# An attention and routed-expert kernel: a second pair of PSUM banks in the first and last unit, and the modulation products moved into the lead tiles

**Trace summary.** How to read it: one execution, slowest core, us unless ns; L and a number is a source line. 1 busy time by engine, 2 the same in 40 slices (tenths; PEclk the granted TensorE clock), 3 DMA queues, 4 the chain that set the end, 5 groups by cost and what they waited for, 6 DMA issues and landing times. The chain is left out here.

```text
span 767.3 us, 21196 instructions
## 1 busy us (share of the span) xinstructions
PE 667.8 (87%) x7438; PEld 424.3 (55%) x7438; DVE 591.8 (77%) x1183; ACT 518.3 (68%) x1061; POOL 481.4 (63%) x635
## 2 busy tenths in 40 slices
PE   6766989989999998999989887674999999999993
PEld 5332434445454554545545443454787878788772
DVE  6677888988989888898888865457677777777774
ACT  2434989889998989989889888632444444444441
POOL 3522576888888898888888778823153544444331
PEclk8897999999999999999999999965999999999997
DMA  8103423234544545535434345358566651323000
GB/s 266 42 8 54 134 80 116 91 132 127 146 135 125 154 131 135 149 97 139 138 124 129 117 153 156 117 226 347 182 200 209 193 162 51 103 73 101 22 20 0
DMA packets 61363, 97.49 MB, mean 127 GB/s; under 512 B 8404, under 2 KB 42317, under 8 KB 60752
## 3 DMA queue, kind: packets, MB, share of 16 engines
q1 hardware_dynamic: 56272, 79.36, 34.0%
q0 software_dynamic: 4992, 16.79, 6.9%
HBM read 69.47 MB, written 34.51 MB: 136 GB/s over the span
## 5 line engine op out<-in xcount | busy, mean ns | idle before, releaser
L1189 DVE TENSOR_REDUCE q_aug<-ps_max 128x2 f16<-128x768 f32 (+2 forms) x192 | 200.6, 1045 | 19.4 <-PE ps_max L677 19.4
L974 ACT ACTIVATE prob<-ps_sc 128x1024 f32<-128x1024 f32 (+1 forms) x192 | 170.0, 885 | 33.7 <-PE ps_sc L704 32.9
L1529 PE MATMUL ps_h<-tok_t,w_all 128*128 128x128 f16 x1872 | 156.2, 220 | 0.5 <-DVE tok_t L1704 0.3
L1529 PEld LDWEIGHTS ps_h<-tok_t,w_all 128*128 x1872 | 131.1, 98 | 41.3 <-issue 1.8
L1599 ACT ACTIVATE hid<-ps_h,b_t 128x128 f32<-128x128 f32 x312 | 89.2, 368 | 95.5 <-PE ps_h L1529 95.5
L1446 POOL DMA_INDIRECT slot_mem<-row_dram,token x39 | 55.4, 1420 | 121.1 <-DVE y L1739 100.8
L440 POOL TENSOR_SCALAR_AFFINE_SELECT prob<-prob 128x512 f32<-128x512 f32 x128 | 85.1, 665 | 55.3 <-ACT prob L974 53.9
L1542 PE MATMUL ps_y<-w_all,hid_parts 128*128 x312 | 118.0, 379 | 2.0 <-DVE hid_parts L1714 1.9
L717 PE MATMUL ps_pv<-prob,v_sb 128*32 128x512 f32 (+3 forms) x1024 | 89.0, 442 | 0.6 <-POOL prob L440 0.5
L488 POOL TENSOR_TENSOR halves<-raw,halves 128x512 f16<-128x512 f32 x64 | 74.5, 1165 | 22.8 <-ACT raw L988 22.8
L1544 PE MATMUL ps_y<-w_all,hid_parts 128*128 x312 | 85.1, 273 | 0.0
(11 more groups left out here) (265 smaller groups left out, 1366.6 us busy)
## 6 DMA issues: line engine op xcount, KB each, us to landing
raw<-w SPq DMA_DIRECT2D x64, 256.0 KB, 3.0
w_dram<-halves SPq DMA_DIRECT2D x64, 256.0 KB, 3.2
w_all<-w_dram SPq DMA_DIRECT2D x20, 512.0 KB, 4.8
row_dram<-rows SPq DMA_DIRECT2D x32, 256.0 KB, 3.3
w_all<-w_dram SPq DMA_DIRECT2D x3, 2048.0 KB, 13.2
mod_rows<-mods_dram SPq DMA_DIRECT2D x16, 256.0 KB, 7.2
row_dram<-mods_dram SPq DMA_DIRECT2D x32, 128.0 KB, 4.7
xs<-x SPq DMA_DIRECT2D x24, 128.0 KB, 3.1
```

The lines of the kernel that those rows point to most:

```text
L974: nc.scalar.activation(p_kb[:, :, first * L:(first + n) * L], ps_sc[:, :, 0:n * L], ACT.Exp, scale=SCALE).then_inc(exp_done, 1)
L1189: nc.vector.tensor_reduce(dst, ps_max[:, :, 0:n * L].rearrange("p j (m l) -> p j m l", m=n), AX.X, ALU.max).then_inc(max_done, 1)
L1529: last = mm(o, w[:, :, k, f, :][:, bass.ds(e, 1), :].rearrange("p e m -> p (e m)"), tok_t[:, j % 2, piece, k, :], start=(n == 0 and f % HF ...
```

**Starting point.**

- time, median of 3 runs: 772.94 us (771.0 to 773.09)
- profiled execution, first to last instruction: 767.3 us
- PE (TensorE) / DVE (VectorE) busy: 667.8 / 591.8 us
- ACT (ScalarE) / POOL (GpSimd) busy: 518.3 / 481.4 us
- mean granted TensorE clock: 0.961 of full

**Reference program.**

```python
mod = (silu(c) @ wmod).reshape(8, 6, 1, -1)
sa, ca, ga, sb, cb, gb = (mod[:, i] for i in range(6))
ga = (2 * (ga >= 0) - 1) * maximum(abs(ga), 0.25)      # gb in the same way
gb = (2 * (gb >= 0) - 1) * maximum(abs(gb), 0.25)
h = layernorm(x) * (1 + ca) + sa
x = x + ga * attention(h)        # causal softmax(rope(Q) rope(K)^T / 4) V, then Wo, with biases
h = layernorm(x) * (1 + cb) + sb
x = x + gb * ffn(h)              # argmax of softmax(h @ switch_w + b) picks w1, gelu, w2; times its probability
```

**Modification.** Unit 0's maxima alternate between `ps_max` and `ps_sc`, and unit 31's scores between `ps_sc` and `ps_max`; TensorE's waits follow. The raw products are issued in lead tiles 1 (gates) and 3 (scale and shift) into `ps_nd`, ahead of the transposes of the tile before, and ScalarE copies them out in tiles 2 and 4. The gate operations on VectorE stand one or two at a time after each maximum of unit 1.

```diff
+        def max_banks(V, s):
+            return ps_sc if V == 0 and s % 2 else ps_max
+        def score_banks(U, s):
+            return ps_max if U == NU - 1 and s % 2 else ps_sc
 ...
# SyncE
-            sp.wait_ge(mods_kept, 1)
+            sp.wait_ge(mods_kept, 2)
             sp.wait_ge(gates_done, 1)
             sp.dma_start(mods_dram.rearrange("g b d -> b g d"), mod_r).then_inc(gates_saved, 16)
 ...
# TensorE, max_scores(V, s)
-                ge(pe, max_done, NSHOT * V + s)
+                if V == 0 and s == 1:
+                    pe.wait_ge(qt_kept, LEAD - 1)
+                    pe.wait_ge(kt_kept, LEAD - 1)
+                ge(pe, max_done, NSHOT * V + s - (V == 0))
+                ps = max_banks(V, s)
 ...
# TensorE, scores(U, s)
                 if s == 0:
                     pe.wait_ge(shift_kept, 2 * U + 2)
+                elif U < NU - 1:
+                    pe.wait_ge(exp_done, NSHOT * U + s)
+                elif s == 1:
+                    pe.wait_ge(max_done, NSHOT * NU)
                 else:
-                    pe.wait_ge(exp_done, NSHOT * U + s)
+                    pe.wait_ge(exp_done, NSHOT * U + s - 1)
+                ps = score_banks(U, s)
 ...
# TensorE, lead tiles
+                if T == 1:
+                    pe.wait_ge(mod_kept, 2)
+                    pe.wait_ge(mod_rest_loaded, 16)
+                    raw_part(ps_nd, 0, 5)
+                    raw_part(ps_nd, 1, 2).then_inc(gates_ps, 1)
                 if T == 2:
                     constant_row(ps_max[:, 1, :])
+                if T == 3:
+                    pe.wait_ge(gates_kept, 1)
+                    raw_part(ps_nd, 0, 4)
+                    raw_part(ps_nd, 1, 3).then_inc(mods_ps, 1)
                 if T:
                     ps_q, ps_v = lead_banks(T - 1)
                     q_transposes(T - 1, ps_q)
                     k_transposes(T - 1, ps_v)
             q_transposes(LEAD - 1, ps_b[:, :])
             k_transposes(LEAD - 1, ps_a[:, :])
+            pe.wait_ge(mods_kept, 2)
             x_transposes(LEAD, ps_nd)
 ...
             for s in range(NSHOT):
                 max_scores(0, s)
-                if s == 0:
-                    pe.wait_ge(mod_rest_loaded, 16)
-                    raw_part(ps_pv, 0, 4)
-                if s == 1:
-                    raw_part(ps_pv, 1, 3).then_inc(mods_ps, 1)
-                if s == 2:
-                    pe.wait_ge(ht_done, KC * LEAD + KC)
-                    raw_part(ps_nd, 0, 5)
-                if s == 3:
-                    raw_part(ps_nd, 1, 2).then_inc(gates_ps, 1)
             shift_rows(0)
 ...
             tokens_first(NU - 1)
-            pe.wait_ge(max_done, NSHOT * NU)
+            pe.wait_ge(exp_done, NSHOT * NU)
             h_transposes(NT - LAG, ps_max[:, 1, :])
-            pe.wait_ge(exp_done, NSHOT * NU)
 ...
# ScalarE, lead tiles, after keep_kt(T - 1)
+                if T == 2:
+                    act.wait_ge(gates_ps, 1)
+                    nc.scalar.activation(mod_r[:, 0:2, :], ps_nd[0:B, :]..., ACT.Copy).then_inc(gates_kept, 1)
+                if T == 4:
+                    act.wait_ge(mods_ps, 1)
+                    nc.scalar.activation(mod_r[:, 2, :], ps_nd[0:B, 0:D], ACT.Identity, bias=1.0).then_inc(mods_kept, 1)
+                    nc.scalar.activation(mod_r[:, 3, :], ps_nd[0:B, D:2 * D], ACT.Copy).then_inc(mods_kept, 1)
 ...
# VectorE
-            def keep_gates():
-                dve.wait_ge(gates_ps, 1)
-                nc.vector.tensor_copy(g, ps_nd[0:B, :]...).then_inc(gates_kept, 1)
 ...
-            def keep_mods():
-                dve.wait_ge(mods_ps, 1)
-                link(nc.vector.tensor_scalar(mod_r[:, 2, :], ps_pv[0:B, 0:D], 1.0, None, ALU.add))
-                nc.vector.tensor_copy(mod_r[:, 3, :], ps_pv[0:B, D:2 * D]).then_inc(mods_kept, 1)
+            def gate_step(s):
+                g = mod_r[:, 0:2, :]
+                if s == 1:
+                    dve.wait_ge(gates_kept, 1)
+                    link(nc.vector.tensor_scalar(mod_s, g, 0.0, 2.0, ALU.is_ge, ALU.mult))
+                    link(nc.vector.tensor_scalar(mod_m, g, -1.0, None, ALU.mult))
+                if s == 2:
+                    link(nc.vector.tensor_tensor(mod_m, mod_m, g, ALU.max))
+                if s == 3:
+                    link(nc.vector.tensor_scalar(mod_m, mod_m, ADA_MIN, None, ALU.max))
+                if s == 4:
+                    link(nc.vector.scalar_tensor_tensor(out=g, in0=mod_s, scalar=-1.0, in1=mod_m, op0=ALU.add, op1=ALU.mult))
+                if s == 5:
+                    nc.vector.tensor_tensor(mod_r[:, 4, :], mod_r[:, 4, :], mod_r[:, 1, :], ALU.mult).then_inc(gates_done, 1)
 ...
             for s in range(NSHOT):
                 maxima(0, s)
-                if s == 2:
-                    keep_mods()
-            keep_gates()
             for U in range(NU):
                 for s in range(NSHOT):
                     if V < NU:
                         maxima(V, s)
+                    if U == 0:
+                        gate_step(s)
 ...
```

More of the change, by code:

```diff
@@ L669, in max_scores @@
                         rows = slice(HW * j, HW * (j + 1))
-                        mm(ps_max[:, j, m * L:(m + 1) * L], q_t[rows, par, pair, qt * P:(qt + 1) * P],
+                        mm(ps[:, j, m * L:(m + 1) * L], q_t[rows, par, pair, qt * P:(qt + 1) * P],
                            k_t[rows, par, pair, 0:L], start=(m == 0), stop=False, skip_group_check=True)
@@ L675, in max_scores @@
                         at = L - P + HW * side
-                        o = ps_max[:, j, 0:n * L].rearrange("p (m l) -> p m l", m=n)[:, :, at:at + HW]
+                        o = ps[:, j, 0:n * L].rearrange("p (m l) -> p m l", m=n)[:, :, at:at + HW]
                         last = mm(o, tri_w[rows, side, :], tri[rows, 0:n, :], start=False, stop=(side == 1),
@@ L703, in scores @@
                         rows = slice(HW * j, HW * (j + 1))
-                        last = mm(ps_sc[:, j, m * L:(m + 1) * L], k_t[rows, par, pair, kb * P:(kb + 1) * P],
+                        last = mm(ps[:, j, m * L:(m + 1) * L], k_t[rows, par, pair, kb * P:(kb + 1) * P],
                                   q_t[rows, par, pair, kb * P:S], start=(m == 0), stop=(m == n - 1),
@@ L844, in _ @@
                     if s == 3:
-                        if U == 0:
-                            pe.wait_ge(mods_kept, 1)
                         weigh(U, 0)
@@ L872, in _ @@
                         if T + 1 < NT:
-                            if U == 0:
-                                pe.wait_ge(gates_kept, 1)
                             ge(pe, att_kept, X + 1)
@@ L973, in exps @@
                 p_kb = prob[:, U % 2, P_AT[kb]:P_AT[kb + 1]].rearrange("p (j mq) -> p j mq", j=2)
-                nc.scalar.activation(p_kb[:, :, first * L:(first + n) * L], ps_sc[:, :, 0:n * L], ACT.Exp,
+                nc.scalar.activation(p_kb[:, :, first * L:(first + n) * L], score_banks(U, s)[:, :, 0:n * L], ACT.Exp,
                                      scale=SCALE).then_inc(exp_done, 1)
@@ L1007, in _ @@
                     keep_kt(T - 1, lead_banks(T - 1)[1])
+                if T == 2:
+                    act.wait_ge(gates_ps, 1)
+                    nc.scalar.activation(mod_r[:, 0:2, :], ps_nd[0:B, :].rearrange("p (g d) -> p g d", g=2), ACT.Copy).then_inc(gates_kept, 1)
+                if T == 4:
+                    act.wait_ge(mods_ps, 1)
+                    nc.scalar.activation(mod_r[:, 2, :], ps_nd[0:B, 0:D], ACT.Identity, bias=1.0).then_inc(mods_kept, 1)
+                    nc.scalar.activation(mod_r[:, 3, :], ps_nd[0:B, D:2 * D], ACT.Copy).then_inc(mods_kept, 1)
                 if T + 1 < LEAD:
@@ L1188, in maxima @@
                 dst = column.rearrange("p (m j) -> p j m", j=2)[:, :, first:first + n]
-                nc.vector.tensor_reduce(dst, ps_max[:, :, 0:n * L].rearrange("p j (m l) -> p j m l", m=n),
+                nc.vector.tensor_reduce(dst, max_banks(V, s)[:, :, 0:n * L].rearrange("p j (m l) -> p j m l", m=n),
                                         AX.X, ALU.max).then_inc(max_done, 1)
```

**Effect.** New time over old: 1.0104, so slower.

| | before | after |
|---|---|---|
| time, median of 4 runs | 771.97 us (769.59 to 773.09) | 778.8 us (778.01 to 780.46) |
| profiled execution, first to last instruction | 767.3 us | 776.7 us |
| mean granted TensorE clock | 0.961 | 0.953 |

The ratio of after to before is 1.0104, with a 95% interval of 1.0081 to 1.0128: the change made the kernel 1% slower. The forecast was 770.8 us. The profiled execution of before is a short one for its kernel, so the two profiles differ by 9.4 us and the medians by 6.8.

What follows compares the result with a forecast made beforehand. The prediction took chains of single engines in the attention phase to bound the kernel, passing shifts nearly whole to the end. Terms 2 - 3 - 0.6 - 0.4 = -2.0 us gave about 771 us; expected 770.8, range 767.5 to 774.2.

Steps and rivals of the forecast that it cites:

- The late save: Unit 1: the later save of the modulations may hold the first exponential for 0.4 us.
- Lead tiles: Tiles ahead of unit 0: raw products enter tiles 1 and 3, ScalarE takes over copies; 2 us longer.
- a wait for the constant row: Lead tile 1: this wait was to hide the delay from the raw products moved there; no separate size.
- Unit 0's maxima: Products run under the preceding reduction with two pairs of banks; four gaps and the copies go, 3 us shorter.
- Unit 0: About 2 us back before the second exponential, less 1 us of VectorE and 0.4 us for the save: 0.6 us shorter.
- Unit 31: ScalarE nearly busy throughout, with 0.49 us idle before one exponential; 0.4 us shorter.
- The strongest way to the other side: Lead tiles: raw products at low clock take twice as long, lead grows 5 to 6 us, 775 us; slower overall 0.15.

**Why the forecast was wrong.**

The forecast was 2 us faster, and the kernel became 1.04% slower (interval 0.81 to 1.28%). The main cause: the gate operations, spread between unit 1's maxima, end 10.7 us later, so that the save of the modulations left at 75.84 us of the span instead of 65.09; SyncE's program then has four 256 KB broadcasts of the saved rows, and behind them on the same queue the load of the third weight piece and the store of the first (pieces of the experts' weights of 256 KB each, which ScalarE scales between the exponentials of the attention). Those landed at 93.3 and 94.0 us, and ScalarE stood still 11.3 us for them in unit 1. With the gate operations put back as one block and everything else as changed the kernel took 767.5 us against 770.54 (ratio 0.996, 0.994 to 0.998); with the spread alone put into the kernel before, 782.43 against 770.54 (1.0131, 1.008 to 1.0183). The step that failed is the price of the later save, put at 0.4 us; with what SyncE issues behind it, it cost 11.3 us.

- **The late save, forecast as a wait of at most 0.4 us before unit 1's first exponential.** That wait came, with 0.33 us. But the forecast stopped there and did not follow SyncE to what its program issues next. The four broadcasts had been through at 79.4 us, 4.5 us before the third piece was needed (83.93). Moved back by 10.75 us, with the piece needed 1.2 us earlier, they could not be. The numbers for this were in the trace of before: the save at 65.09, four broadcasts with up to 10.4 us to land, the piece's use at 83.93.
- **Order or lateness.** With the save as late as in the change but one broadcast issued per unit behind the weight transfers, the kernel took 768.28 us against 770.71 (ratio 0.9962), and ScalarE waited for no piece. With all four behind unit 0's transfers it took 772.3 us against 770.54 (1.0025), and the wait, now 2.5 us, was for the next piece behind them. So in these runs a transfer waited for what stood ahead of it in its queue. The Trainium skill's page "DMA: Bandwidth & Descriptors" (section "Queues, rings and completion order") says that SyncE owns one row of rings and that on each DMA engine descriptors are consumed in ring order. The traces agree: here the weight piece and the store landed 0.6 and 1.3 us after the last broadcast ahead of them (92.7, 93.3, 94.0 us).
- **Lead tiles (the five tiles projected ahead of unit 0), forecast 2 us longer for the products and copies moved into them.** The first reduction of unit 0's maxima started 2.02 us later (53.77 for 51.75), but the match is partly luck, as two changes of the clock nearly cancel. The pair of products in tile 1 delayed TensorE by 0.49 us (30.56 for 30.07). What hid the rest was not a wait for the constant row, as forecast, for TensorE went into that row without idle time in both kernels; its wait for VectorE's copy ahead of the next tile shrank from 2.14 to 0.56 us. In the tile after that the kernel before ran partly at the lower clock and the changed one did not, so the changed kernel was 0.67 us ahead at the copy of V before the second pair (38.92 for 39.59). From 30 to 40 us the granted clock was 0.83 in both traces with the products in unit 0's maxima and 1.00 in all four with them in the lead tiles. The second pair and the copies then cost 1.68 us: the last lead tile's first copy on ScalarE (`q_aug<-rot`) started 1.01 us later (48.75 for 47.74). The last 1.01 us came in the last transposes, which ran at the lower clock in the changed kernel. The rows below give the stretches from 30 to 40 and from 50 to 60 us, before and then after (length, busy time and count of TensorE, its weight loads, VectorE, ScalarE and GpSimd, granted clock, DMA share, GB/s):

```profile
30.00:40.00 10.00, 8.88 (x53) 4.71 (x53) 5.94 (x17) 3.39 (x7) 2.81 (x5) 0.83 0.05 15
50.00:60.00 10.00, 7.04 (x66) 3.27 (x62) 7.56 (x10) 1.41 (x2) 0.67 (x1) 1.00 0.01 2
```

```profile
30.00:40.00 10.00, 8.01 (x55) 4.39 (x55) 6.34 (x19) 5.15 (x11) 3.73 (x6) 1.00 0.10 27
50.00:60.00 10.00, 6.26 (x60) 4.15 (x61) 7.93 (x11) 1.44 (x2) 0.67 (x1) 0.50 0.00 0
```

- **Unit 0's maxima, forecast 3 us shorter by a second pair of banks and without the copies.** Right: 9.47 us became 6.05, 3.4 us less, even at the granted clock of 0.50 (the 1.2 GHz level).
- **Unit 0, forecast 0.6 us shorter net: 2 us back from ScalarE's wait, 1 us spent on the gate operations late in the unit, 0.4 us for the save.** Nearly nothing came: from its transposes to those of unit 1 it took 15.62 us, and 15.82 before. ScalarE's 2.50 us wait fell to 0.71 us, but its last exponential came only 1.21 us earlier in the unit, and with the gate operations late in the unit 1.75 us passed from there to the next unit's transposes instead of 0.74. With the gate operations as one block ahead of unit 1's first maximum it took 15.10 us.
- **Unit 31, forecast 0.4 us shorter by ScalarE's wait of 0.49 us before one exponential.** Near in size only: between the copies of the weighted sums of units 30 and 31 9.26 us passed instead of 9.53, 0.27 us less. But the wait named stayed, at 0.51 us; the gain came earlier in the unit, where the third exponential started 2.56 us behind the first instead of 2.97.
- **The strongest way to the other side, named as raw products at the low clock that make the lead 5 to 6 us longer.** Each pair took 1.89 us, no more per product than the 1.03 us of before, and the loss came from another place.

Without the spread the rest of the change gained 3.0 us (767.5 against 770.54, ratio 0.994 to 0.998); with the spread, and the broadcasts issued one per unit, it gained 2.4 us (768.28 against 770.71, ratio 0.9943 to 0.9981).

**What to carry to other kernels.**

When an operation moves, find every engine that waits for its semaphore, the DMA-issuing one too, and read on in that engine's program: all that it issues later moves with it, in order. For each transfer behind it compare the landing with the moment of its use; the slack here was 3.2 us and the shift 10.75. A wait that is off the critical path on the compute engines can be the head of a queue that is not. Here bulk transfers without a near use cost nothing measurable when they were issued one at a time behind those that have one.

**What the runs showed that was not expected.**

- Four broadcasts of 256 KB, each of two saved rows of 1 KB to 128 partitions, took 12.3 us from the first issue to the last landing before the change (67.12 to 79.4) and 14.8 us after it, while a weight piece of the same 256 KB, issued ahead of the broadcasts, landed in 2.9 us.
- With the four broadcasts still under way, SyncE's own issue of the third piece grew from 0.34 us to 2.70 us: the issuing engine was held as well.
- In ScalarE's stall TensorE stood idle for 10.57 us, until 96.13, and the granted clock fell to 0.50 from 90 to 98 us. The first weighted sums after it took 1.51 us where the kernel before took 0.85, and unit 1 lost 11.95 us (24.39 for 12.44), more than the wait of 11.3.
